# First item's front reordered, rope buffers apart for queries and keys, and a new order of events

### What does this kernel compute?

```python
def ffn(x):                          # x: layernorm of the residual stream
    h = rmsnorm(x, norm1_w)
    q = rope(heads(h @ Wq.T))
    latent = layernorm(h @ Wdkv.T, ln_g, ln_b)
    k, v = rope(heads(latent @ Wuk.T)), heads(latent @ Wuv.T)
    x = x + merge(softmax(causal(q @ k.T / sqrt(8))) @ v) @ Wo.T
    h = rmsnorm(x, norm2_w)
    top = argmax(h @ gate_w.T + gate_b)            # one of 4 experts
    return x + (relu(h @ W1[top].T + b1[top]) @ W2[top].T + b2[top])
x = x + 0.5 * ffn(layernorm(x))
y = layernorm(x)
x = x + y + softmax(cosine_similarity(y, y)) @ y
x = x + 0.5 * ffn(layernorm(x))
```

### What does the change do?

The first item's front has its own functions: its power in two operations of four columns, the norm of two tiles on VectorE and two on ScalarE, the transposes tile by tile as each is ready, u after the copy of the transposes, and its latent norm on VectorE. The cosine and sine tables are asked for once the first input is there, W2 and the inputs of items 2 and 3 after the first stacks. For all items, queries and keys have rope buffers of their own, and a split is two events instead of one. The experts' setup on VectorE (1 in the string) and the idle experts' sum on TensorE with its split (2) are apart. The weights of the values are stored 9 columns apart, not 32, and read 32 wide. The order of all events is new; the first of its ten lines is shown.

```diff
-FRONT = ("moments", "norm", "T_N", "LATENT", "zn", "Q", "T_Z", "split_q", "K", "split_k")
+FRONT = ("moments", "norm", "T_N", "LATENT", "zn", "Q", "T_Z", "K", ("split_k", 0), ("split_k", 1), "load")
...
+    elif stream == "q":
+        names = [("split_q", part) for part in range(2)]
...
-STREAMS = "fmspoce"
+STREAMS = "fqmspoce"
 
 MERGE = """
-ff0fffffffffs1fmmmmmmmfmmmmfmmmmmmmmssmmsfmmsfssmffspfsssfpssfpsspsssssmmpsmpmmpmmpsmmcmccmmmmcmmfmm
...
+fff0fffffqsfqff1mmmmmmmmmmfmf2mmmmmmfmmmfsmmmsssffmsfssfsssqfpsqffpsspssspssfpsspmmmpmpmmcmmmccmmmmm
...
-    setup = {"0": ("work", "LATENT_W", 0), "1": ("work", "OWN", 0)}
+    setup = {"0": ("work", "LATENT_W", 0), "1": ("experts", 0, 0), "2": ("work", "OWN", 0)}
...
-        rope_a = sb("rope_a", [P, T])
-        rope_b = sb("rope_b", [P, T])
+        rope_a = [sb(f"rope_a_{s}", [P, T]) for s in "qk"]
+        rope_b = [sb(f"rope_b_{s}", [P, T]) for s in "qk"]
...
-        v = sb("v", [P, NT, NH, 32])
+        v = sb("v", [P, NT, NH * (HD + 1) + 32 - (HD + 1)])
...
-            for dst, src in ((n1w[:, :], w["n1"]), (wdkv[:, :], w["WdkvT"]), (wq[:, :], w["WqT"]), (lng[:, :], w["ln_g"]),
-                             (lnb[:, :], w["ln_b"]), (wukv_raw[:, 0:P], w["WukT"]), (wukv_raw[:, P:], w["WuvT"])):
+            for dst, src in ((n1w[:, :], w["n1"]), (wdkv[:, :], w["WdkvT"]), (wq[:, :], w["WqT"])):
                 sp.dma_start(dst, src).then_inc(loads, 16)
             sp.dma_start(q_stack_d[N_SLOT:, :, :], w["pad_q"]).then_inc(padded, 16)
-            for dst, src in ((b1[:, :], w["b1T"]), (w2[:, :, :], w["W2T"]), (w1_raw, w["W1T"]), (n2w[:, :], w["n2"]),
-                             (gate[:, :], w["gateT"]), (gate_b[:, :], w["gate_b"].to_broadcast([P, NE])),
-                             (b2[:, :], w["b2"]), (wo[:, :], w["WoT"])):
-                sp.dma_start(dst, src).then_inc(late_loads, 16)
 
             for i in range(2):
                 for j in range(2):
                     sp.dma_start(ks[i][64 * j + MAXROW:64 * j + 64, :, :],
                                  w["pad_k"].rearrange("s (d j p) n -> j (s d) p n", d=HD, j=2)[j]).then_inc(padded, 16)
-            for item in range(1, B):
-                load_x(item)
+            load_x(1)
+            for dst, src in ((b1[:, :], w["b1T"]), (n2w[:, :], w["n2"]), (gate[:, :], w["gateT"]),
+                             (gate_b[:, :], w["gate_b"].to_broadcast([P, NE])), (b2[:, :], w["b2"]), (wo[:, :], w["WoT"]),
+                             (w1_raw, w["W1T"])):
+                sp.dma_start(dst, src).then_inc(late_loads, 16)
...
-            sp.wait_ge(padded, 16 * 5)
             for what, k, item in SCHEDULE:
-                if what == "split_q":
+                if (what, k) == ("split_q", 1):
                     store_stack(item, 0)
-                elif what == "split_k":
+                elif (what, k) == ("split_k", 1):
+                    store_stack(item, 1)
+                elif what == "load":
+                    if item == 0:
+                        sp.wait_ge(padded, 16 * 5)
                     load_stack(item, 0, 0)
-                    store_stack(item, 1)
                     load_stack(item, 1, 0)
                     load_stack(item, 0, 1)
                     load_stack(item, 1, 1)
+                    if item == 0:
+                        sp.dma_start(w2[:, :, :], w["W2T"]).then_inc(w2_loaded, 16)
+                        for later in range(2, B):
+                            load_x(later)
...
+            def first_power():
+
+                pool.wait_ge(*pow_in.at(0, 1))
+                for given, cols in ((pow_out.sem, slice(NT, 2 * NT)), (first_u_pow, slice(0, NT))):
+                    pool.tensor_tensor(factor_in[:, cols], powin[:, cols], half_pow[:, cols], ALU.pow).then_inc(given, 1)
...
+            def first_tile(dst, src, factor, shift, t):
+                return nc.scalar.activation(dst[:, t, 0:src.shape[2]], src[:, t, :], ACT.Identity, scale=factor[:, t:t + 1], bias=shift[:, t:t + 1])
+
+            def first_norm():
+
+                act.wait_ge(*shift_in_ready.at(0, 1))
+                for t, made in ((0, first_n_act), (1, n_ready.sem)):
+                    first_tile(n, x[0], factor_in[:, NT:2 * NT], shift_in[:, 1, :], t).then_inc(made, 1)
+
+            def first_input():
+                act.wait_ge(first_u_shift, 1)
+                normed(u[0], x[0], factor_in[:, 0:NT], shift_in[:, 0, :]).then_inc(u_ready.sem, 1)
...
-                nc.scalar.activation(parts[:, s, part, :], (rope_a, rope_b)[part][:, :], ACT.Copy)\
+                nc.scalar.activation(parts[:, s, part, :], (rope_a, rope_b)[part][s][:, :], ACT.Copy)\
...
+            for dst, src in ((lng[:, :], w["ln_g"]), (lnb[:, :], w["ln_b"]), (wukv_raw[:, 0:P], w["WukT"]), (wukv_raw[:, P:], w["WuvT"])):
+                act.dma_start(dst, src).then_inc(loads, 16)
+            act.wait_ge(zero_ready, 1)
+            nc.scalar.activation(met_act[:, :], zero[:, :], ACT.Exp)
+            act.wait_ge(*x_loaded[0].at(0, 16))
             for dst, src in ((cos, w["cos"]), (sin, w["sin"])):
                 act.dma_start(dst[:, :], src).then_inc(tables, 16)
-            act.wait_ge(setup_pool, 1)
-            nc.scalar.activation(met_act[:, :], zero[:, :], ACT.Exp)
...
-                    for part in range(2):
-                        cast(item, "qk".index(what[-1]), part)
+                    cast(item, "qk".index(what[-1]), k)
...
+                elif (k, item) == ("LATENT", 0):
+                    first_input()
...
+            def turned_as_made(src, made):
+
+                def emit(bank):
+                    for t, ready in made:
+                        pe.wait_ge(*ready)
+                        last = pe.transpose(bank[:, t * P:(t + 1) * P], src(t), ident[:, :])
+                    return last
+                return emit
...
-                            last = pe.matmul(bank[32 * j:32 * j + 32, q0:T], v[:, kt, 4 * g + j, :],
+                            last = pe.matmul(bank[32 * j:32 * j + 32, q0:T], v[:, kt, (HD + 1) * (4 * g + j):(HD + 1) * (4 * g + j) + 32],
...
...
                     return setup_latent
                 if name == "OWN":
                     pe.wait_ge(setup_dve, 2)
+                    pe.wait_ge(w2_loaded, 16)
...
+                if name == "T_N" and item == 0:
+                    return turned_as_made(lambda t: n[:, t, :], ((2, (first_n, 1)), (0, (first_n_act, 1)), (3, (first_n, 2)),
+                                                                 (1, n_ready.at(0, 1))))
...
                 if name == "LATENT":
+                    if item == 0:
+                        pe.wait_ge(setup_dve, 1)
...
+                if name == "T_Z" and item == 0:
+                    return turned_as_made(lambda t: zn[:, t, :], ((0, (first_z, 1)), (1, (first_z, 2)), (2, (first_z, 3)),
+                                                                  (3, read_out(0, "LATENT"))))
...
                 if name == "V":
+                    pe.wait_ge(*read_out(item, "T_Z"))
+                    if item == 0:
+                        pe.wait_ge(*read_out(0, "LATENT_W"))
...
-            def setup_latent():
+            def first_weights():
 
                 dve.wait_ge(loads, 16 * 7)
                 dve.wait_ge(setup_pool, 2)
...
                 V_.tensor_scalar(lat_affine[:, 0:LAT], ident[0:LAT, 0:LAT], lng[:, 0:1], None, ALU.mult)
                 V_.tensor_copy(lat_affine[:, LAT:LAT + 1], lnb[:, :])
                 V_.tensor_scalar(wq[:, :], wq[:, :], n1w[:, 0:1], None, ALU.mult).then_inc(setup_dve, 1)
+
...
+            def latent_weights():
+
+                bank = bank_of(0, "LATENT_W")
+                dve.wait_ge(*filled(0, "LATENT_W"))
+                V_.tensor_copy(wk[:, :], W[bank][:, 0:P])
+                V_.tensor_copy(wv[:, :], W[bank][:, P:2 * P]).then_inc(w_free[bank].sem, 1)
+
+                dve.wait_ge(tables, 32)
+                then(V_.tensor_scalar(sin[P // 2:, :], sin[P // 2:, :], -1.0, None, ALU.mult))
+
+            def setup_experts():
...
                 for j in range(2):
                     h0, h1 = 64 * j, 64 - 64 * j
                     V_.tensor_copy(turn_halves[h0:h0 + 64, 0, :], ident_b[h1:h1 + 64, :])
                     ins = V_.tensor_copy(turn_halves[h0:h0 + 64, 1, :], mask_q[h1:h1 + 64, T - P:T])
                 ins.then_inc(masks_ready, 1)
-                bank = bank_of(0, "LATENT_W")
-                dve.wait_ge(*filled(0, "LATENT_W"))
-                V_.tensor_copy(wk[:, :], W[bank][:, 0:P])
-                V_.tensor_copy(wv[:, :], W[bank][:, P:2 * P]).then_inc(w_free[bank].sem, 1)
-
-                dve.wait_ge(tables, 32)
-                then(V_.tensor_scalar(sin[P // 2:, :], sin[P // 2:, :], -1.0, None, ALU.mult))
-
-            def setup_experts():
-
-                dve.wait_ge(late_loads, 16 * 8)
+                dve.wait_ge(late_loads, 16 * 7)
...
+
+            def split_own():
+
                 bank = bank_of(0, "OWN")
```

(131 more changed lines are left out.)

### Where does the old version spend its time?

The page is one execution under the profiler, slowest core; times in us unless marked ns, Lnnn a source line. Parts: engine busy times, 40 slices in busy tenths (PEclk is TensorE's granted clock), DMA queues, the critical chain, the costliest instruction groups (busy, mean ns, idle before and its releaser), DMA issues.

```text
span 636.0 us, 12799 instructions
## 1 busy us (share of the span) xinstructions
PE 562.8 (88%) x4680; PEld 373.5 (59%) x4680; DVE 447.5 (70%) x1578; ACT 363.9 (57%) x579; POOL 156.4 (25%) x298
## 2 busy tenths in 40 slices
PE   3377777799989999998999899989999999999997
PEld 2254334546666548754676554855477555756986
DVE  4798749854997779776986579865998779532330
ACT  3321762489357764686348845488635964696433
POOL 3140341035102322133022411234211321142100
PEclk9985879689999999999999989999999999999999
DMA  7830160016003500053000620016100430000000
GB/s 225 197 90 6 55 166 2 6 51 165 4 2 118 138 2 1 8 166 83 2 5 20 180 53 2 5 37 176 42 1 8 150 83 3 8 18 1 1 18 18
DMA packets 29405, 36.78 MB, mean 58 GB/s; under 512 B 3482, under 2 KB 25166, under 8 KB 29006
## 3 DMA queue, kind: packets, MB, share of 16 engines
q1 hardware_dynamic: 29054, 35.43, 20.4%
q10 hardware_dynamic: 288, 0.52, 0.2%
HBM read 20.82 MB, written 15.38 MB: 57 GB/s over the span
## 4 chain that ended last, share of the span: by engine, by line
PE 40%; DVE 35%; ACT 10%; DMA 7%; issue 4%; POOL 1%; SPq 1%; DVEq 0%; ACTq 0%; POOLq 0%
DVE junk L1064 15%; PE accum_y L899 10%; PE work L767 8%; ACT pT L608 5%; DVE row_max L1057 4%; PE score L864 3%; PE score L883 3%; PE work L712 3%; PE work L699 3%; PE work L713 2%; PE work L714 2%; DMA k_stack_d<-parts 2%; PE work L721 2%; PE work L704 2%; DMA ks<-k_stack_d 2%
## 5 line engine op out<-in xcount | busy, mean ns | idle before, releaser
L1064 DVE CUSTOM_DVE_ANT_0 junk<-score,mask_q 128x128 bf16<-128x128 f32 (+3 forms) x384 | 162.8, 486 | 23.4 <-PE score L864 22.8
L608 ACT ACTIVATE pT<-score 128x1024 f32<-128x1024 f32 x160 | 156.3, 1030 | 22.2 <-PE score L883 21.4
L519 POOL TENSOR_SCALAR_AFFINE_SELECT pT<-pT 128x256 f32<-128x256 f32 (+1 forms) x224 | 97.7, 453 | 207.9 <-ACT pT L608 206.5
L899 PE MATMUL accum_y<-w,hid 128*128 128x128 f32 x1024 | 139.5, 280 | 0.2 <-ACT hid L682 0.2
L899 PEld LDWEIGHTS accum_y<-w,hid 128*128 128x128 f32 x1024 | 128.2, 191 | 16.2 <-issue 10.4
L682 ACT ACTIVATE hid<-work,b 128x512 f32<-128x512 f32 x128 | 87.3, 688 | 84.2 <-PE work L714 83.5
L864 PE MATMUL score<-ks,qs 64*128 64x384 bf16 (+3 forms) x512 | 66.6, 323 | 26.1 <-DVE row_max L1057 12.9
L767 PE MATMUL work<-pT,v 128*32 128x512 f32 (+3 forms) x1024 | 78.2, 447 | 1.4 <-ACT hid L682 0.5
L883 PE MATMUL score<-qs,ks 64*128 64x384 bf16 (+3 forms) x512 | 56.6, 306 | 10.5 <-ACT pT L608 5.5
L712 PE MATMUL work<-xe,w 128*128 128x512 f32 x128 | 63.1, 493 | 2.2 <-DVE xe_low L1142 2.0
L864 PEld LDWEIGHTS score<-ks,qs 64*128 64x128 bf16 x512 | 20.8, 98 | 60.4 <-issue 21.4
(11 more groups left out here) (162 smaller groups left out, 798.0 us busy)
## 6 DMA issues: line engine op xcount, KB each, us to landing
qs<-q_stack_d SPq DMA_DIRECT2D x32, 256.0 KB, 4.2
ks<-k_stack_d SPq DMA_DIRECT2D x32, 192.0 KB, 4.3
q_stack_d<-parts SPq DMA_DIRECT2D x8, 384.0 KB, 2.8
k_stack_d<-parts SPq DMA_DIRECT2D x8, 384.0 KB, 4.1
q_stack_d<-parts SPq DMA_DIRECT2D x8, 256.0 KB, 2.2
k_stack_d<-parts SPq DMA_DIRECT2D x8, 256.0 KB, 3.6
x_item<-in_x SPq DMA_DIRECT2D x4, 256.0 KB, 10.3
w<-in_W2T SPq DMA_DIRECT2D x1, 1024.0 KB
```

Source lines behind the costliest of these rows:

```text
L519: ins = pool.affine_select(out=tile, in_=tile, compare_op=ALU.is_ge, fill=0.0, base=0, pattern=[[0, tile.shape[1]], [1, P]], channel_multi ...
L608: nc.scalar.activation(dst, src, ACT.Exp, scale=SCALE).then_inc(sc_free[i].sem, 1)
L899: last = pe.matmul(accum_y[:, t * P:(t + 1) * P], hid[:, c % 4, t * P:(t + 1) * P], w2[:, c, :], start=False, stop=(c == NCH - 1 and t == ...
L1064: ins = V_.tensor_tensor_reduce(junk[:, i, spare:spare + cols], SC[i][:, j, to:to + cols], mask_q[:, T - cols:T], 1.0, -3e38, ALU.add, ALU ...
```

### What were the times without the change?

| what | value |
|---|---|
| median of 3 runs | 638.49 us |
| the profiled execution, and its span in the trace | 637.69 us, 636.0 us |
| busy share of TensorE, VectorE, ScalarE, GpSimd | 88%, 70%, 57%, 25% |
| chain that ended last: TensorE, VectorE, ScalarE, DMA | 40%, 35%, 10%, 7% |
| TensorE busy from 0 to 28.6, 28.6 to 62.6, 200 to 300 us | 10.91, 23.01, 94.81 us |
| VectorE busy from 0 to 28.6, 28.6 to 62.6, 200 to 300 us | 15.23, 32.66, 76.41 us |
| mean granted TensorE clock | 0.957 |
| VectorE's waits for ScalarE's casts ahead of the first and second subtraction of a split (lines 1040, 1043) | 14.1 us (11 waits), 11.1 us (16 waits) |

### What was expected?

VectorE was taken to bind up to about 62 us, TensorE after 100 us. About 2 us gained at 62 us and 3 to 4 us later, with the new order unsized, went with a forecast of 633 us, range 624 to 642.

### What happened to the run time?

Faster: a run takes 1.4% less time than it did.

The changed kernel took 629.94 us (median of 4 runs, 628.03 to 633.58), the kernel before beside it 639.32 us: a ratio of 0.9859 (95% interval 0.9825 to 0.9893). In six later runs the ratio was 0.9868 (0.983 to 0.9905). The predicted time was 633 us.

The account below looks back on a forecast made before the run.

Parts of the forecast that it names:

- 2 us on the front: At 62 us, after the first item's front: about 1 us gained by the earlier front alone, 2 with the rest.
- The front's chain: First item, before its first transposes: about 2.4 us off the chain, some 0.7 taken back by the latent weights' product.
- the balance at 62 us: First item's maxima: 5 us earlier start, less 2.7 us moved work and 2 us stall, about 1 us gained.
- moved work: Within the 5 us lead at the first maximum: 2.7 us only moved, item 1's moments and the idle experts' sum's split.
- stall at the idle experts' sum: Between the maxima's halves: 32 products, 5.91 us, twice as long at half clock; VectorE has some 4 us left; 2 us stall.
- The strongest way to the other side: Idle experts' products run at half clock, stall VectorE 8 us, new order gives nothing back: about 643 us; slower: 0.16.
- The later term: After the front: separate rope buffers and split events take most of VectorE's 25.2 us waits before its subtractions; 3 to 4 us.

### Why the prediction came out as it did

**The main cause is the first item's shorter front.** With it and the code common to all variants (two sets of rope buffers, splits in two events, the narrower store of the values), but the order behind it as before and the idle experts' sum where it was, the kernel took 633.36 us beside 640.43 (ratio 0.9893, 0.9875 to 0.991), of the 0.9868 of the whole change in the same rounds. With the first item's old functions and loads put back under the new order, it took 635.86 us (0.9937 beside 0.9859); 5.0 us of the gain (2.5 to 7.5) are gone. The front was taken out whole: how much its loads give and how much its functions is not shown.

**The time** (633 us forecast, 629.94 measured) lay in the range, and its direction was right, but partly by luck. The forecast put 2 us on the front and 3 to 4 us on the splits; the runs put 5 us or more on the front, and show no gain for the split events by themselves.

**The front's chain was read right, its end by luck.** Half a power, half a norm and the removal of u, less the latent weights' product, were to give 1.7 us net (2.4 less 0.7; the savings as named come to 3.2, not 2.4). From the first statistics to the latent's product the chain went from 7.38 us to 5.68, by 1.70. The forecast put the last subtraction near 25 us and the first maximum near 34.5; they came at 23.30 and 34.81 us. Two things were not counted, and they cancel. The first input, with the cosine and sine tables (256 KB each) no longer asked for beside it, lands after 2.68 us, not 4.33, 1.65 us earlier. (The first statistics start at 3.58 to 3.83 us in all six traces with the new loads, at 4.82 to 5.27 in the four with the old.) And VectorE, done with the experts' weights at 32.9 us, waits 1.86 us for scores that wait for the key stack's load (4.90 us in the chain): the front now ends in a transfer.

**The step that failed is the balance at 62 us:** 5 us of lead, less 2.7 of moved work, less 2 of stall at the idle experts' sum, "about 1 us is gained" (the terms themselves leave 0.3). The lead left at the end of the first item's maxima was 3.8 us (69.67 to 65.88). The moved work was sized well (2.6 us). Of the stall, 0.69 us came, and nothing in a second trace; 1.09 us more, in both, were a wait for a power. What the forecast left out are waits that the new order removes. In the kernel before, scores of the first item's exponentials stood between the maxima of the second half (61.55 to 63.3 us), and VectorE waited for TensorE; four rows of its timeline:

```profile
48.31 1.22 DVE L1057 TENSOR_REDUCE row_max<-score 128x2 f32<-128x1024 f32 x1 [0.45 <-PE score L872]
...
54.33 8.27 DVE L1057 TENSOR_REDUCE row_max<-score 128x2 f32<-128x256 f32 x11 [0.36 <-PE score L872]
64.08 1.22 DVE L1057 TENSOR_REDUCE row_max<-score 128x2 f32<-128x1024 f32 x1 [1.49 <-PE score L872]
...
67.60 1.23 DVE L1052 TENSOR_REDUCE row_max<-score 128x4 f32<-128x1024 f32 x1 [0.96 <-PE score L872]
```

These are 3.3 us. In the new order the maxima stand almost without a break, and one wait of 0.45 us is left:

```profile
58.17 3.55 DVE L1154 TENSOR_REDUCE row_max<-score 128x2 f32<-128x1024 f32 x4 [0.45 <-PE score L935]
...
62.84 2.35 DVE L1149 TENSOR_REDUCE row_max<-score 128x4 f32<-128x1024 f32 x2
```

So the balance reads 4.8 us of lead, less 2.6 of moved work, less 1.8 of stalls, plus 2.8 of waits removed: 3.2 of the 3.8 us. A difference at that point does reach the end: two kernels that differ only in the place of the idle experts' sum (between the halves, or ahead of both) and in W2's load were 4.6 and 5.4 us apart there in their traces, and 3.8 us (1.7 to 5.9) at the end.

**The strongest way to the other side**, the idle experts' sum holding VectorE up for 8 us, is a true mechanism that the new order avoids. With the new front and the old order, and the sum between the halves, VectorE waited 5.00 us for it and the gain fell to 0.5%. The guess that it would run at half clock and take twice 5.91 us did not come true: 4.3 to 6.2 us in the traces.

**The later term**, 3 to 4 us because separate buffers and split events take away most of VectorE's 25.2 us of waits, was not earned as told. The waits fell only to 14.3 us. In the old order, with the old front, moving the second split events on left them at 26.7 us and gave 0.3%; putting all splits behind the keys' rope halved them but made the kernel 1.5% slower, since VectorE then waits 14.4 us for the keys' product. In the new order, putting the queries' two splits right ahead of the keys' rope, and the keys' two side by side, cost 15 us. Yet the kernel with the new front and the old order, its splits side by side at their old places, has 22.8 us of these waits and took 633.36 us, 1.6 us more than the whole change beside it. What such waits cost is not VectorE's time but what it holds meanwhile: in the kernel that lost 15 us TensorE waited 9.0 us after 200 us for a work bank that the keys' rope had yet to read, in the one with the old places 0.6 us for a bank that a rope had yet to read. The Trainium skill, page "PSUM — Partial Sum Buffer", section "Engine vs sequencer instructions", says that the queues of ScalarE and VectorE are strictly first in, first out. The trace agrees: one wait at a split (up to 3.6 us in the kernel that lost 15 us) holds the rope behind it, and with it the bank.

**What the order gives by itself stays partly open.** In the three traces with the new order and freed splits TensorE is idle 19.3 to 21.6 us after 200 us, with the old order 21.3 to 25.0 (without the kernel whose splits stand behind the rope, 31.3). In time the new order was worth 4.0 us with the old front (0.63%, common code included), and on top of the new front 1.6 us, with nothing inside its interval. The front under the old order gave 1.07%, the order under the old front 0.63%, both together 1.32%. Both contain the common code, which with the second split events moved gave 0.29% (0.02 to 0.56) under the old front and order; counted once, they add up to 1.4%.

Open too is why the kernels with the new front gain more than their maxima show. In the old order the lead at the end of the maxima was 2.4 and 3.2 us in two traces, and the gain 6.9 us, of which 1.9 us (0.1 to 3.6) may be the common code. With the idle experts' sum between the halves the maxima even ended 2.2 us later than in the kernel before, and the time was still 0.48% shorter (0.2 to 0.76%), 3.1 us. The rest is within the intervals or unexplained.

### What carries over to other kernels?

Where one engine sets the pace of the first stage, shorten the chain ahead of its first unit: here 4.2 us at the first maximum, between the old and the new front in the same order, were worth about 5.0 us (2.5 to 7.5) at the end. Keep large loads from running beside the first input, and count the transfers that remain, which can end the chain. Work of another engine that is moved out of such a front, as the idle experts' sum, needs a place where the engine that sets the pace has longer work of its own, or it comes back as a wait. And price a wait of an engine by what it holds, a bank or the operations behind it, not by its own length.

### Not expected

The same changed program had the first maximum at 34.81 us in one trace and at 36.58 us in another, with spans of 626.2 and 634.0 us. Most of the 1.8 us at the first maximum is the sine table, which is now asked for behind the first input. VectorE waits for it ahead of the latent's statistics; the row of each trace:

```profile
10.39 0.42 DVE L1011 TENSOR_SCALAR sin<-sin 64x512 f32<-64x512 f32 x1 [0.60 <-DMA sin<-in_sin]
```

```profile
12.28 0.42 DVE L1011 TENSOR_SCALAR sin<-sin 64x512 f32<-64x512 f32 x1 [2.26 <-DMA sin<-in_sin]
```

The statistics start at 11.20 us in the first and at 12.82 in the second. In all six traces with the new front VectorE waits for this table (0.60 to 2.27 us), in the four with the old front never: the load that was moved off the input's way has become the next wait, and in five of the six it, not TensorE's product, ends last ahead of the statistics. As one trace lies 1.2% above another of the same program, a single trace settles no change of that size; the timed runs, with their intervals, must.

The record of the granted clock can be wrong. From 32 to 44 us the changed kernel and the variant of it with side-by-side splits run the same program, and the windows say 1.00 (2.4 GHz) for one and 0.50 (1.2 GHz) for the other. First the changed kernel, its window and its score products of 33 to 40 us (count, ns minimum/median/maximum), after 13.9 us in which TensorE did nothing:

```profile
36.00:40.00 4.00, 3.01 (x32) 1.52 (x34) 4.00 (x7) 0.00 (x0) 0.00 (x0) 1.00 1.00 301
```

```profile
L927 PE MATMUL score<-ks,qs x18: 263/505/611, 33.8 to 39.6; 64*128 64x128 bf16 x6, 64*128 64x384 bf16 x6, 64*128 64x512 bf16 x6
```

Then the same two views of that variant:

```profile
36.00:40.00 4.00, 2.83 (x32) 1.51 (x34) 4.00 (x7) 0.00 (x0) 0.00 (x0) 0.50 0.98 284
```

```profile
L927 PE MATMUL score<-ks,qs x18: 263/505/612, 34.0 to 39.8; 64*128 64x128 bf16 x6, 64*128 64x384 bf16 x6, 64*128 64x512 bf16 x6
```

The products last the same, so one record is wrong. In the kernel before, the same 18 products took 282/505/612 ns at a record of 0.50 (52 to 60 us), so it is the 1.00 that does not fit. The 0.969 of the changed kernel's profiled run against 0.957 before is thus no evidence for a gain by the clock. The Trainium skill, page "TensorE: Matmul & The Clock Gate", section "Seeing it yourself", warns that the clock's trace events have been seen to be unreliable. The trace agrees: 263/505/611 ns at a record of 1.00 stand beside 263/505/612 at one of 0.50.
